# A constant column in the second product, the squares summed in a step of their own, and new orders, in a kernel of four graph layers

### Which function is being tuned?

```python
def hypergraph_conv(x, adj, W, b):
    H = (adj != 0).astype(x.dtype)
    w = adj.reshape(N, -1)[:, :C]
    xw = jnp.einsum('ncd,hd->nch', x, W)
    Dn = jnp.einsum('nce,ne->nc', H, w)
    Dn = jnp.where(Dn > 0, 1.0 / Dn, 0.0)
    Be = H.sum(axis=1)
    Be = jnp.where(Be > 0, 1.0 / Be, 0.0)
    m = Be[:, :, None] * jnp.einsum('nce,nch->neh', H, xw)
    return Dn[:, :, None] * jnp.einsum('nce,neh->nch', H, m) + b

h = jax.nn.relu(hypergraph_conv(x, adj, W1, b1))      # 512 hidden features
h = layer_norm(h, gamma, beta)
y = hypergraph_conv(h, adj, W2, b2)
```

### What was edited?

The second added column of weights holds -1/512² in place of zero, so the second product gives minus the scaled sum beside the sum, and the one-element VectorE multiply that formed it is gone. The sum of the turned squares is a VectorE step of its own, `mean_sq`, placed separately in the order. For pairs 0 to 2 the turned squares stay where they were and that step waits for the second product, as before; for pair 3 they go to pair 0's banks, once pair 0's outputs have been formed, and the step waits only for the turn. The 4 KB of mask rows are loaded right behind the columns. The orders of all engines are new; the part of them that concerns the fourth layer is shown.

```diff
     "sync": """
-        wqk0 x_a x_b wqk1 adjT.0 cols wv0 x.1 mask_rows x.2 adjT.1 x.3 w2 rows adjT.2 wv1 adjT.3 w31 w32 adj
+        wqk0 x_a x_b wqk1 adjT.0 cols mask_rows wv0 x.1 x.2 adjT.1 x.3 adjT.3 w2 rows wv1 adjT.2 w31 adj w32
     """,
     "tensor": """
...
-        average1.2 turn_s.0 turn2.1 mix1.3 values1a.3 average2.0 values1b.3 scores1.3 turn2.2 hidden2.1
-        turn_D.0 average1.3 turn_s.1 hidden2.2 gather.0 turn_s.2 average2.1 turn2.3 first_0.0 first_1.0
+        average1.2 turn_s.0 mix1.3 turn2.1 values1a.3 average2.0 values1b.3 scores1.3 turn2.2 turn_D.0
+        hidden2.1 average1.3 turn_s.1 hidden2.2 gather.0 turn_s.2 average2.1 turn2.3 first_0.0 first_1.0
         turn_D.1 hidden2.3 average2.2 turn_s.3 second_b.0 gather.1 second_a.0 turn_D.2 average2.3 first_1.1
-        gather.2 first_0.1 turn_sq.0 turn_D.3 first_1.2 first_0.2 gather.3 second_b.1 second_a.1 first_0.3
-        turn_sq.1 first_1.3 scatter_a.0 second_b.2 scatter_b.0 turn_sq.2 second_a.2 second_a.3 turn_sq.3
-        second_b.3 scatter_a.1 scatter_b.1 scatter_b.2 scatter_a.2 scatter_a.3 scatter_b.3
+        gather.2 turn_sq.0 first_0.1 turn_D.3 first_0.2 first_1.2 second_b.1 gather.3 second_a.1 turn_sq.1
+        first_0.3 first_1.3 scatter_a.0 second_a.2 turn_sq.2 second_b.2 scatter_b.0 scatter_a.1 second_a.3
+        turn_sq.3 second_b.3 scatter_b.1 scatter_a.2 scatter_b.2 scatter_a.3 scatter_b.3
...
-        stats3.3 deg.3 lo3.2 aggr3.3 var_h_a.0 neg3.3 eps3.3 scaleG.3 lo_h_1.1 lo_h_0.1 z_a.0 var_h_b.0 lo3.3
-        lo_h_0.2 lo_h_1.2 var_h_a.1 z_b.0 var_h_b.1 out_a.0 lo_h_0.3 lo_h_1.3 var_h_b.2 out_b.0 z_b.1
-        var_h_a.2 z_a.1 z_b.2 var_h_a.3 z_a.2 var_h_b.3 out_a.1 out_b.1 z_a.3 z_b.3 out_b.2 out_a.2 out_a.3
...
+        deg.3 stats3.3 mean_sq_b.0 lo3.2 aggr3.3 lo_h_1.1 eps3.3 mean_sq_a.0 neg3.3 scaleG.3 lo_h_0.1
+        var_h_a.0 var_h_b.0 lo3.3 lo_h_1.2 mean_sq_b.1 z_a.0 z_b.0 mean_sq_a.1 lo_h_0.2 var_h_a.1 out_a.0
+        lo_h_0.3 var_h_b.1 lo_h_1.3 z_a.1 mean_sq_a.2 mean_sq_b.2 var_h_b.2 out_b.0 var_h_a.2 z_b.1 out_a.1
+        z_a.2 mean_sq_a.3 mean_sq_b.3 var_h_a.3 z_b.2 var_h_b.3 out_b.1 z_a.3 out_a.2 z_b.3 out_b.2 out_a.3
         out_b.3
...
-        rstd3.1 xb.2 rstd3.2 sqsum.0 xb.3 xbh.1 rstd3.3 rstd_h_a.0 xbh.2 rstd_h_b.0 sqsum.1 sqsum.2 rstd_h_a.1
-        rstd_h_b.1 sqsum.3 rstd_h_b.2 rstd_h_a.2 xbh.3 rstd_h_a.3 rstd_h_b.3
...
+        rstd3.1 sqsum.0 rstd3.2 xb.2 xbh.1 xbh.2 rstd3.3 xb.3 rstd_h_b.0 sqsum.1 rstd_h_a.0 sqsum.2 rstd_h_a.1
+        rstd_h_b.1 sqsum.3 rstd_h_a.2 rstd_h_b.2 xbh.3 rstd_h_a.3 rstd_h_b.3
...
@@ -122,6 +123,11 @@
         def own(g, b, first=0, n=BANK):
 
             return flat(g, (B if b == 0 else A) + first, n)
+
+
+        def turned_squares(g, b):
+
+            return own(0 if g == NG - 1 else g, b, D + 4, P)
 
 
         m1_bank = [flat(3 - c, B, D + 1) for c in range(C)]
@@ -516,7 +522,7 @@
 
                     act.wait_ge(s_consts, 1)
                     sc.activation(w32_p[0][:, :, D], ones[:, 0:K], ACT.Copy)
-                    sc.activation(w32_p[0][:, :, D + 1], ones[:, 0:K], ACT.Copy, scale=0.0)
+                    sc.activation(w32_p[0][:, :, D + 1], ones[:, 0:K], ACT.Copy, scale=-1.0 / (DH * DH))
                     for i in range(2):
                         sc.activation(w32_p[1][:, :, D + i], ones[:, 0:K], ACT.Copy, scale=0.0)
                     act.wait_ge(s_centred, 1)
@@ -650,16 +656,18 @@
                 v.tensor_tensor(hidden_lo[g % 2][:, half, :, :], hidden[g][:, half, :, :],
                                 hidden_hi[g % 2][:, half, :, :].bitcast(F32), ALU.subtract).then_inc(s_hid_lo[h], 1)
 
+            def hidden_mean_square(b, g):
+                if g < NG - 1:
+                    dve.wait_ge(s_z_mm[b], g + 1)
+                dve.wait_ge(s_sq_mm, g + 1)
+                v.tensor_scalar(hT[g][:, 0, b, :], turned_squares(g, b), 1.0 / DH, 0.0, ALU.mult, ALU.add,
+                                accum_out=mean_square[g][:, b:b + 1]).then_inc(s_lnh[g][b], 1)
+
             def hidden_variance(b, g):
 
-                minus_scaled = mv[g][:, b, 1:2]
                 dve.wait_ge(s_z_mm[b], g + 1)
-                dve.wait_ge(s_sq_mm, g + 1)
-                v.tensor_scalar(minus_scaled, own(g, b, D, 1), -1.0 / (DH * DH), None, ALU.mult)
-                v.tensor_scalar(hT[g][:, 0, b, :], own(g, b, DV + 2, P), 1.0 / DH, 0.0, ALU.mult, ALU.add,
-                                accum_out=mean_square[g][:, b:b + 1]).then_inc(s_lnh[g][b], 1)
                 dve.wait_ge(s_lnh[g][b], 1)
-                v.scalar_tensor_tensor(var[g][:, b:b + 1], own(g, b, D, 1), minus_scaled, mean_square[g][:, b:b + 1],
+                v.scalar_tensor_tensor(var[g][:, b:b + 1], own(g, b, D, 1), own(g, b, D + 1, 1), mean_square[g][:, b:b + 1],
                                        ALU.mult, ALU.add).then_inc(s_lnh[g][b], 1)
                 dve.wait_ge(s_lnh[g][b], 2)
                 v.tensor_scalar(var[g][:, b:b + 1], var[g][:, b:b + 1], 0.0, EPS, ALU.max, ALU.add).then_inc(s_lnh[g][b], 1)
@@ -849,6 +857,8 @@
                 if step == "lo3":
                     low_turned(3, g)
                 for b in range(PAIR):
+                    if step == f"mean_sq_{'ab'[b]}":
+                        hidden_mean_square(b, g)
                     if step == f"var_h_{'ab'[b]}":
                         hidden_variance(b, g)
                     if step == f"z_{'ab'[b]}":
@@ -964,8 +974,11 @@
                     pe.wait_ge(s_sqsum, 2 * g + 2)
                     for h in range(2):
                         pe.wait_ge(s_hid_lo[h], g + 1)
-                    for b in range(PAIR):
-                        last = turn(own(g, b, DV + 2, P), squares[g % 2][:, 0, b, :])
+                    if g == NG - 1:
+                        pe.wait_ge(s_out[0], 1)
+                        pe.wait_ge(s_out[1], 1)
+                    for b in range(PAIR):
+                        last = turn(turned_squares(g, b), squares[g % 2][:, 0, b, :])
                     last.then_inc(s_sq_mm, 1)
                 if step == "gram":
                     pe.wait_ge(s_bhas, g + 1)
```

More of the change, by code:

```diff
@@ L27 @@
         m0 turn0.0 m1 gather0.0 vecs project0_a.0 turn0.1 gather0.1 project0_b.0 project0_a.1 turn_w.0 turn0.2
-        turn0.3 project0_b.1 turn_soft.0 gather0.2 turn_w.1 gather0.3 gram.0 project0_a.2 turn_soft.1
-        project0_b.2 project0_a.3 turn_w.2 turn1.0 gram.1 project0_b.3 mix1.0 turn_soft.2 turn_w.3 values1a.0
-        turn1.1 scores1.0 values1b.0 mix1.1 turn_soft.3 values1a.1 average1.0 values1b.1 turn1.2 gram.2
+        project0_b.1 turn0.3 turn_soft.0 gather0.2 turn_w.1 gather0.3 gram.0 project0_a.2 turn_soft.1
@@ L31 @@
+        project0_b.2 project0_a.3 turn1.0 turn_w.2 gram.1 project0_b.3 mix1.0 turn_soft.2 turn_w.3 turn1.1
+        values1a.0 values1b.0 scores1.0 mix1.1 turn_soft.3 values1a.1 average1.0 values1b.1 turn1.2 gram.2
         scores1.1 bw2 mix1.2 average1.1 turn2.0 values1b.2 values1a.2 turn1.3 scores1.2 hidden2.0 gram.3
-        average1.2 turn_s.0 turn2.1 mix1.3 values1a.3 average2.0 values1b.3 scores1.3 turn2.2 hidden2.1
-        turn_D.0 average1.3 turn_s.1 hidden2.2 gather.0 turn_s.2 average2.1 turn2.3 first_0.0 first_1.0
+        average1.2 turn_s.0 mix1.3 turn2.1 values1a.3 average2.0 values1b.3 scores1.3 turn2.2 turn_D.0
@@ L38 @@
+        first_0.3 first_1.3 scatter_a.0 second_a.2 turn_sq.2 second_b.2 scatter_b.0 scatter_a.1 second_a.3
+        turn_sq.3 second_b.3 scatter_b.1 scatter_a.2 scatter_b.2 scatter_a.3 scatter_b.3
     """,
     "vector": """
-        stats0.0 aggr0.0 neg0.0 eps0.0 has.0 lo_m0 binv.0 lo0.0 stats0.1 aggr0.1 eps0.1 neg0.1 stats0.2 has.1
-        binv.1 aggr0.2 lo_m1 neg0.2 lo0.1 stats0.3 w0_a.0 aggr0.3 eps0.2 neg0.3 w0_b.0 out_vecs eps0.3 w0_a.1
-        wrow.0 wa prow.0 lo0.2 soft.0 w0_b.1 x1.0 wrow.1 stats1.0 aggr1.0 eps1.0 prow.1 lo0.3 has.2 soft.1
@@ L43 @@
[L43 to L47, removed]
@@ L48 @@
-        aggr2.3 a2.1 neg2.3 deg.1 lo3.0 x3.1 leaky.2 stats3.1 eps2.3 lo2.3 aggr3.1 eps3.1 a2.2 scaleG.1 neg3.1
-        lo_h_0.0 s2.3 lo_h_1.0 x3.2 leaky.3 stats3.2 deg.2 aggr3.2 a2.3 eps3.2 neg3.2 lo3.1 scaleG.2 x3.3
-        stats3.3 deg.3 lo3.2 aggr3.3 var_h_a.0 neg3.3 eps3.3 scaleG.3 lo_h_1.1 lo_h_0.1 z_a.0 var_h_b.0 lo3.3
-        lo_h_0.2 lo_h_1.2 var_h_a.1 z_b.0 var_h_b.1 out_a.0 lo_h_0.3 lo_h_1.3 var_h_b.2 out_b.0 z_b.1
-        var_h_a.2 z_a.1 z_b.2 var_h_a.3 z_a.2 var_h_b.3 out_a.1 out_b.1 z_a.3 z_b.3 out_b.2 out_a.2 out_a.3
+        stats0.0 aggr0.0 neg0.0 eps0.0 lo_m0 has.0 lo0.0 binv.0 stats0.1 aggr0.1 eps0.1 neg0.1 stats0.2 has.1
@@ new lines @@
+        stats0.3 aggr0.2 aggr0.3 w0_a.0 neg0.3 eps0.3 lo0.1 eps0.2 neg0.2 binv.1 w0_b.0 lo_m1 out_vecs w0_a.1
+        wrow.0 wa prow.0 lo0.2 soft.0 w0_b.1 x1.0 wrow.1 stats1.0 aggr1.0 eps1.0 prow.1 lo0.3 soft.1 shift1.0
+        x1.1 w0_a.2 stats1.1 w0_b.2 aggr1.1 has.2 eps1.1 wrow.2 lo1.0 w0_a.3 shift1.1 w0_b.3 prow.2 binv.2
```

(28 more changed lines are left out.)

### What did one profiled run look like?

The page is one execution under the profiler, slowest core; times in us unless marked ns, Lnnn a source line. Parts: engine busy times, 40 slices in busy tenths (PEclk is TensorE's granted clock), DMA queues, the critical chain, the costliest instruction groups (busy, mean ns, idle before and its releaser), DMA issues.

```text
span 103.2 us, 2270 instructions; the slowest of 8 cores (102.0 to 103.2 us)
## 1 busy us (share of the span) xinstructions
PE 95.9 (93%) x656; PEld 87.0 (84%) x656; DVE 82.1 (80%) x393; ACT 72.0 (70%) x181; POOL 68.7 (67%) x91
## 2 busy tenths in 40 slices
PE   6986699999999999999999998999999999999960
PEld 6965488778788999999999986997999999999920
DVE  0052597899989989999999899988978957789990
ACT  4025285677549875799995999999989999991000
POOL 4011676587979999799948744550689596779810
PEclk9999999999999999999999999999999999999999
DMA  3999999610000000000000000000000000002025
GB/s 56 260 212 277 338 385 321 192 56 2 0 0 3 0 3 6 3 0 0 0 0 6 0 0 0 0 0 10 0 0 3 0 0 0 6 0 102 0 105 203
DMA packets 3728, 6.58 MB, mean 64 GB/s; under 512 B 514, under 2 KB 2050, under 8 KB 3716
## 3 DMA queue, kind: packets, MB, share of 16 engines
q1 hardware_dynamic: 3716, 6.44, 20.3%
HBM read 5.39 MB, written 1.05 MB: 62 GB/s over the span
## 4 chain that ended last, share of the span: by engine, by line
PE 79%; DMA 8%; DVE 4%; SPq 2%; issue 2%; ACT 1%; POOL 1%; DVEq 0%; ACTq 0%; POOLq 0%
PE psum L872 71%; PE psum L868 8%; DMA cols<-in_cols_dram 8%; DVE XA L676 1%; ACT H L445 1%; DVE H L671 1%; DVE hidden_lo L650 1%; POOL adm L382 1%; PE psum L1006 1%; SPq L265 0%; SPq L271 0%; SPq L263 0%; SPq L261 0%; SPq L269 0%; DVEq L94 0%
## 5 line engine op out<-in xcount | busy, mean ns | idle before, releaser
L323 POOL TENSOR_TENSOR rstd<-var,minus_half 128x2 f32<-128x2 f32 x16 | 11.5, 717 | 13.8 <-DVE var L623 13.7
L642 DVE TENSOR_TENSOR hT_lo<-psum,hT_hi 128x512 fp32r<-128x512 f32 x16 | 10.9, 679 | 1.3 <-ACT hT_hi L594 0.7
L445 ACT ACTIVATE H<-XA,nmr 128x256 f32<-128x256 f32 x16 | 7.3, 506 | 5.5 <-DVE nmr L629 5.3
L455 ACT ACTIVATE hT_hi<-psum 128x512 fp32r<-128x512 f32 x12 | 7.1, 593 | 4.4 <-PE psum L868 4.4
L872 PE MATMUL psum<-pw_lo,hidden_hi 128*128 128x258 f32 x32 | 9.7, 302 | 0.2 <-DVE hidden_lo L650 0.2
L872 PE MATMUL psum<-hT_lo,pw_hi 128*128 128x256 f32 x32 | 9.5, 296 | 0.0
L872 PE MATMUL psum<-pw_hi,hidden_lo 128*128 128x258 f32 x32 | 9.0, 283 | 0.0
L872 PE MATMUL psum<-pw_hi,hidden_hi 128*128 128x258 f32 x32 | 9.0, 282 | 0.0
L872 PE MATMUL psum<-hT_hi,pw_lo 128*128 128x256 f32 x32 | 9.0, 280 | 0.0
L872 PE MATMUL psum<-hT_hi,pw_hi 128*128 128x256 f32 x32 | 8.9, 279 | 0.0
L416 POOL TENSOR_TENSOR xb<-XB,rows 128x512 f32<-128x512 f32 x4 | 5.4, 1342 | 5.3 <-DVE XB L843 5.3
(11 more groups left out here) (170 smaller groups left out, 361.0 us busy)
## 6 DMA issues: line engine op xcount, KB each, us to landing
raw<-in_w_dram SPq DMA_DIRECT2D x2, 512.0 KB, 10.4
XA<-in_x_dram SPq DMA_DIRECT2D x3, 256.0 KB, 8.2
out_dram<-XA SPq DMA_DIRECT2D x3, 256.0 KB, 2.2
raw<-in_wqk_dram SPq DMA_DIRECT2D x1, 513.0 KB, 7.0
raw<-in_wqk_dram SPq DMA_DIRECT2D x1, 512.0 KB, 4.3
adjT<-in_adjT_dram SPq DMA_DIRECT2D x4, 128.0 KB, 8.2
wv<-in_wv_dram SPq DMA_DIRECT2D x2, 256.0 KB, 8.5
adj<-in_adj_dram SPq DMA_DIRECT2D x1, 512.0 KB, 11.8
```

The source lines that it names most:

```text
L323: gp.tensor_tensor(rstd[g][:, :], var[g][:, :], minus_half[:, :], ALU.pow).then_inc(s_ln[g], 1)
L445: last = sc.activation(H[g][:, b, :], X[l][g][:, b, :], ACT.Relu, bias=nmr[g][:, b:b + 1])
L455: sc.activation(hT_hi[g][:, :, :, :], quarters(g, A), ACT.Copy).then_inc(s_hi[l], 1)
L642: v.tensor_tensor(hT_lo[g][:, :, :, :].rearrange("p c b n -> p (c b n)"), flat(g, A), hT_hi[g][:, :, :, :].bitcast(F32).rearrange("p c b n ...
```

### What were the times without the change?

| | |
|---|---|
| median of 3 runs | 105.14 us (104.71 to 105.85) |
| profiled execution | 105.0 us, its span on the slowest core 103.2 us |
| spans of the eight cores | 102.0 to 103.2 us |
| TensorE busy | 95.9 us (93%) |
| VectorE busy | 82.1 us (80%) |
| ScalarE busy | 72.0 us (70%) |
| GpSimd busy | 68.7 us (67%) |
| granted TensorE clock | 0.99 to 1.00 on every core |

### What was expected?

TensorE, busy for 93% of the span, was taken as the bound. Terms of 0.37 us (tail chain), 0.3 us (filled waits) and about 0.1 us gave 0.8 us off 105.14: 104.4 us, range 103.6 to 105.5 us.

### Did it help?

The kernel now needs 0.76% more time.

The changed kernel takes 105.50 us (median of 20 runs), the kernel before 104.83 us (20 runs, those of the first table among them). The ratio is 1.0076 with a 95% interval of 1.0055 to 1.0096: about 0.8 us slower. It leaves out the slow executions, in which cores of a die ran at a lower granted clock or the time was over 1.5% above the fastest, so it isn't the quotient of the two medians.

A forecast was written before the change was run, and what follows sets the result against it.

The forecast's parts named there:

- The step that failed: Up to the end of the last second product: no matmul is removed, so only new orders can gain, 0.3 us.
- The 0.3 us of filled waits: New orders fill part of TensorE's 1.1 us of waits for ScalarE's normalised features; counted as 0.3 us gained.
- The other wait that the prediction read: TensorE's 1.0 us for GpSimd's masked adjacency, which waits for the column load; said to stay, as the load comes no earlier.
- the term of 0.37 us: Behind pair 3's last second product, VectorE's multiply and reduction of turned squares leave the chain: 0.37 us gained.
- the scatter that moved ahead of the last second product: In the tail: one more scatter there takes back most of an addition done 0.41 us earlier; 0 to 0.3 us counted.
- The rival that the prediction named: VectorE reaches the reduction of squares early and stalls, delaying low halves: two 0.7 us stalls, 106.2 us; slower by over 1%: 0.15.

### Why was the prediction wrong?

The prediction said 104.4 us, slightly faster; the kernel became 0.76% slower. Point by point:

**Main cause.** A GpSimd addition that reads two SBUF tensors (it rebuilds pair 3's turned features in the second layer, 1.28 us) now starts 0.11 us ahead of a VectorE product that also reads two SBUF tensors (`eb`, pair 2's product of the exponentials with the adjacency, in the same layer), and the product has to wait for it. The product takes 1.45 us in place of 0.44 us, TensorE waits 0.6 us for it on every core, and the stage of TensorE from the third layer's first product with its weights (`hidden2.0`) to pair 2's second-layer average grows from 1.98 to 2.75 us. That 0.77 us is the loss; what the other stages lose and gain comes to 0.1 us in all. With GpSimd's addition held back until the product was done, and nothing else altered, the changed kernel had a ratio of 0.9994 (0.9965 to 1.0023) to the kernel before. With orders alone changed in the kernel before so that GpSimd's addition started 0.03 us ahead, the product took 1.53 us and the ratio was 1.0148 (1.0081 to 1.0215).

**Why the new orders brought it about.** Between the same addition for pair 2 and this one GpSimd has three steps in both kernels: 2.39 us for the low half of `w31` (the fourth layer's first weights), an addition of a bias (1.3 us) and a power (0.7 us). Before, they filled its time and it wasn't free until 0.12 us after the product had started. Doing `w31`'s low half first isn't enough: with that move and one small VectorE step put ahead of the product, in the kernel before, GpSimd's addition still started 0.11 us behind the product and the ratio was 1.0004 (0.9960 to 1.0049). What the changed kernel adds is that GpSimd comes to pair 2's addition 0.64 us sooner, counted from the product. Its power for pair 3 ahead of that gets its variance from VectorE sooner (0.49 us of idle time are gone) and takes 0.70 us in place of 0.96 us. GpSimd then loses 0.36 us waiting for the input of the third layer's first power, and is still ahead. This is read from the timelines; which of the moved steps is needed wasn't run by itself. An engine that isn't the bottleneck got free sooner, and took from VectorE, which TensorE waits for here.

**How the two exclude each other.** The Trainium skill, page "SBUF — State Buffer", section "Who interferes with whom", has a VectorE instruction with two SBUF inputs contend with a GpSimd instruction that reads SBUF, and the section "SBUF: two separate sides" calls the shared pair an exclusive lock that the instruction which starts first holds to its end. The traces agree: with GpSimd's addition cut into two halves of 0.7 us the product took 0.90 us, in place of 1.45 us, and was done before the second half, which took 0.91 us; when the product was first it kept its 0.44 us and the addition took 1.46 us in place of 1.28 us. In either order the two together took about 0.15 us less than their 1.28 and 0.43 us one behind the other, so a small part of an instruction isn't shut out; which part, no run shows. A VectorE instruction with one input in SBUF and one in PSUM kept its 0.66 to 0.69 us beside GpSimd.

**The step that failed.** The prediction held that up to the end of the last second product new orders could only gain, and put 0.3 us down for them. They lost 0.77 us there, in the one product that GpSimd now holds up. The prediction had read TensorE's list of waits, in which a collision that hasn't happened yet doesn't stand, and hadn't asked which VectorE instructions share inputs of this kind with GpSimd, nor how near to each other they start. In the kernel before the product was ahead of the addition by only 0.12 us.

**The 0.3 us of filled waits.** It was mis-sized as well. Of the 1.1 us in which TensorE waited for ScalarE's features 0.74 us lie at 8 us, at the start, behind the loads; what is left is 0.4 us, at 64 us. From pair 2's average to the first scatter, where it lies, TensorE needs 38.99 us after and 39.02 us before, so the new orders gained at most 0.03 us of it. The other wait that the prediction read, 1.0 us for the masked adjacency, and held to stay, was that of one core: the other seven had 0.5 us or less before, and the eight have 0.2 to 0.7 us after.

**The tail.** The multiply and the reduction of squares did leave the chain behind the last second product. But the term of 0.37 us was twice what they are worth: with the code of the change alone and all orders as before, the tail went from 3.62 to 3.44 us, 0.18 us, and the ratio was 0.9961 (0.9923 to 1.0000). The reason is the wait behind it: VectorE's next two steps are additions that need TensorE's scatters. The second of these scatters ends 0.86 us after the last second product in both kernels, and the addition behind it could start only at 0.90 us in place of 1.09 us, 0.19 us sooner. The new orders then gave up those 0.18 us: from the first scatter to the last addition 10.89 us after, 10.84 us before, 10.67 us with the code alone. The prediction suspected the scatter that moved ahead of the last second product; put back, in the changed kernel with GpSimd's addition held back, it changed nothing (10.89 us). What remains, an addition between the last two scalings, was only read from the timelines.

**The rival that the prediction named** (low halves late behind the reduction of squares, 106.2 us) didn't occur: TensorE's stage from pair 2's average to the first scatter is no longer than before (38.99 against 39.02 us). VectorE does stand 0.54 us in front of a reduction of squares near the end (at 92.9 us on core 0), but TensorE doesn't wait for that. The direction was right and the mechanism wasn't.

### What carries over to other kernels?

When orders change, list the VectorE instructions with two SBUF inputs that the busiest engine waits for, and see which GpSimd instruction that reads SBUF can start just ahead of each; a lead of 0.1 us decides about 1 us here. If one must run beside it, hold it back by a semaphore (here the whole loss was regained) or cut it into shorter instructions. Price what leaves a chain by what the step behind it waits for next, not by its own length: 0.37 us left the chain, and 0.18 us was gained.

### What did the runs show of the hardware?

A blocked instruction counts as busy in the profile: VectorE's product shows 1.45 us of work and none of the stall as idle time, so VectorE's busy share doesn't give it away. The place to look is the spread within a group: 426/426/1447 ns for four equal instructions. The changed kernel has two more such cases, the same product in the third layer for pairs 2 and 3 (696 and 961 ns, where the kernel before has 418 and 392 ns). TensorE's stage there isn't longer, so they cost nothing:

```profile
L840 DVE TENSOR_TENSOR eb<-ea,adjT x4: 394/554/961, 53.3 to 73.2; 128x256 f32<-128x256 f32 x4
```

The price can be worked out. In each of five such meetings on core 0 (the one at fault, the one with the halved addition, the one brought about in the kernel before, and these two, beside a GpSimd addition of 1.30 us that had run for 0.89 us and one of 0.75 us that had run for 0.06 us) the product ended 0.28 us behind the end of GpSimd's instruction. Alone it takes 0.39 to 0.43 us, so by these traces it loses what is left of GpSimd's instruction, less 0.11 to 0.15 us.

And the instruction that waits isn't behind the other engine's whole queue: two GpSimd instructions that stood ready one after the other left room for the VectorE product between them.
